# The last product of a Strassen-like matmul, reordered by pairs of column blocks

### What is the reference?

```python
# x: (8, 512, 2048) f32; adapter ids and lengths: one int per batch element
# L0: weight (16, 2048, 2048) f32, one adapter's matrix for each batch element
x = x + einsum('bsi,boi->bso', x, weight[adapter_ids])
# L1: masked mean over the last axis, a 5-tap convolution along the 512 rows, a gate
mask = arange(2048)[None, :] < length[:, None]
y = einsum('bet,bt->be', x, mask) / length[:, None]
yc = conv1d(y, conv_w, padding=2)              # along e
x = x + x * sigmoid(yc)[:, :, None]
```

### Which lines change?

Product 4 goes pair by pair: both row tiles of pair 0, then both of pair 1. VectorE takes pair 0's C21 sums out of PSUM for both row tiles; T4 is summed for pair 1 alone, and covers both row tiles (256 rows). In the small matmul the T4 sums become the stationary side (2 columns) and x moves (256 columns); the result lies along the row of two partitions, ScalarE copies it to SBUF, and two more matmuls (`turn_sums`) turn it into columns. The order of the last scalings and stores follows the pairs, and some of VectorE's work changes places.

```diff
     def finished_last(n, h):
-        return IN_ORDER + PAIRS * h + n + 1
+        return IN_ORDER + 2 * n + h + 1
...
-        T4_SUMS_AT = psum[:, V[0], 1, 0:CHUNKS]
+        T4_ROWS_AT = psum[:2, V[0], 1, :HALF]
+        T4_SUMS_AT = psum[:, V[0], 1, HALF:HALF + 2]
...
 
         ALL, EARLY, LATE = slice(0, P), slice(0, EDGE), slice(EDGE, P)
         ACT_PARTS = [(0, 0, ALL, chunks(0, 3), False), (0, 1, EARLY, chunks(0, 3), False),
+                     (1, 3, ALL, chunks(0, 0), True), (1, 3, ALL, chunks(1, 1), False),
                      (1, 2, ALL, chunks(0, 0), True), (1, 2, ALL, chunks(1, 1), False),
-                     (1, 3, ALL, chunks(1, 1), False), (1, 1, LATE, chunks(0, 3), False),
-                     (1, 3, ALL, chunks(0, 0), True)]
-        DVE_PARTS = [(1, 2, ALL, chunks(2, 2), True), (1, 2, ALL, chunks(3, 3), False),
-                     (1, 3, ALL, chunks(3, 3), False),
-                     (1, 3, ALL, chunks(2, 2), True)]
+                     (1, 1, LATE, chunks(0, 3), False)]
+        DVE_PARTS = [(1, 3, ALL, chunks(3, 3), False), (1, 2, ALL, chunks(3, 3), False),
+                     (1, 2, ALL, chunks(2, 2), True), (1, 3, ALL, chunks(2, 2), True)]
 
         def operands_of(opened, t, rows, cols, from_u):
 
...
             sp.wait_ge(scaled_act, 2)
             store(sp, 1, EARLY, chunks(0, 3))
             sp.wait_ge(scaled_act, 4)
-            sp.wait_ge(scaled_dve, 2)
-            store(sp, 2, ALL, chunks(0, 3))
-            sp.wait_ge(scaled_dve, 3)
+            store(sp, 3, ALL, chunks(0, 1))
+            sp.wait_ge(scaled_dve, 1)
             store(sp, 3, ALL, chunks(3, 3))
             sp.wait_ge(scaled_act, 6)
+            sp.wait_ge(scaled_dve, 3)
+            store(sp, 2, ALL, chunks(0, 3))
+            sp.wait_ge(scaled_act, 7)
             store(sp, 1, LATE, chunks(0, 3))
-            sp.wait_ge(scaled_act, 7)
-            store(sp, 3, ALL, chunks(0, 1))
             sp.wait_ge(scaled_dve, 4)
             store(sp, 3, ALL, chunks(2, 2))
             sp.wait_ge(stored, 16 * 7)
...
             scale(0)
             w_hi(1, 4, 3)
             scale(1)
-            act.wait_ge(t4_summed, PAIRS * KT)
-            nc.scalar.copy(t4_parts[:, :, 0, :], t4_sums[:, :, :]).then_inc(t4_rounded, 1)
+            act.wait_ge(t4_summed, KT)
+            nc.scalar.copy(t4_parts[:, :, 0], t4_sums[:, :]).then_inc(t4_rounded, 1)
+            act.wait_ge(t4_rows_summed, 1)
+            nc.scalar.copy(t4_rows[:, :], T4_ROWS_AT).then_inc(t4_rows_ready, 1)
             act.wait_ge(t4_sum_ready, 1)
             act.wait_ge(parts_cleared, 1)
-            nc.scalar.copy(part[:, ST - 1, CHUNKS:], T4_SUMS_AT).then_inc(t4_sum_read, 1)
+            nc.scalar.copy(part[:, 2:, CHUNKS + 1], T4_SUMS_AT).then_inc(t4_sum_read, 1)
             open_gate(1)
-            for k in range(2, 6):
+            act.wait_ge(unit_used, finished_last(0, 1))
+            for k in range(2, 7):
                 scale(k)
-            act.wait_ge(unit_used, finished_last(0, 1))
-            scale(6)
 
         @block.vector
         def _(dve):
...
             def sum_tile(n, c, t):
                 masked_sum(out_tile(n, c, t), 2 * n + c, part[:, t, 2 * n + c:2 * n + c + 1])
 
-            def sum_c21(n):
-                dve.wait_ge(unit_used, finished_last(n, 0))
-                masked_sum(psum[:, U[n], 0], 2 * n, part[:, 2, CHUNKS + n:CHUNKS + n + 1])
+            def sum_c21(h):
+                dve.wait_ge(unit_used, finished_last(0, h))
+                masked_sum(psum[:, U[0], h], 0, part[:, 2 + h, CHUNKS:CHUNKS + 1])
 
             def sum_u3(n, h):
 
                 dve.wait_ge(unit_used, finished(n, 7))
-                nc.vector.scalar_tensor_tensor(out=next_junk(), in0=psum[:, U[n], h], scalar=2.0 * h - 1.0,
-                                               in1=(in_c22, counted)[h][:, n, :], op0=ALU.mult, op1=ALU.mult,
+                nc.vector.scalar_tensor_tensor(out=next_junk(), in0=psum[:, U[n], h], scalar=2.0 * n - 1.0,
+                                               in1=(in_c22, counted)[n][:, n, :], op0=ALU.mult, op1=ALU.mult,
                                                accum_out=part[:, 2 + h, 2 * n:2 * n + 1]).then_inc(summed, 1)
                 sum_count[0] += 1
                 written()
 
-            def sum_t4(n, k):
-
+            def sum_t4(k):
+
+                n = 1
                 wait_operand(dve, n, "T4", k // 2)
                 nc.vector.scalar_tensor_tensor(out=next_junk(), in0=column[:, :], scalar=len_rel[:, 2 * n:2 * n + 1],
                                                in1=w_unit(n, "T4", k // 2)[:, k % 2 * ROWS:(k % 2 + 1) * ROWS],
-                                               op0=ALU.is_lt, op1=ALU.mult, accum_out=t4_sums[:, k, n:n + 1]
+                                               op0=ALU.is_lt, op1=ALU.mult, accum_out=t4_sums[:, k:k + 1]
                                                ).then_inc(t4_summed, 1)
                 t4_count[0] += 1
                 written()
...
             take_off_e6(0)
             lo_w(0, 7, 3)
             lo_w(1, 7, 0)
+            add_ident(1, "T3", 2)
+            add_ident(1, "T3", 3)
+            lo_w(1, 7, 1)
             dve.wait_ge(acc_read_dve, dve_read("e6_0"))
             sum_tile(0, 1, 0)
             sum_tile(0, 1, 1)
-            add_ident(1, "T3", 2)
-            add_ident(1, "T3", 3)
-            lo_w(1, 7, 1)
             lo_w(1, 7, 2)
             take_off_e6(1)
             lo_w(1, 7, 3)
             add_ident(0, "T4", 0)
             add_ident(0, "T4", 1)
-            lo_w(0, 4, 0)
-            lo_w(0, 4, 1)
             dve.wait_ge(acc_read_dve, dve_read("e6_1"))
             sum_tile(1, 1, 0)
             sum_tile(1, 1, 1)
             join_sums(slice(0, 2))
-            lo_w(0, 4, 2)
-            for k in range(4):
-                sum_t4(0, k)
-            lo_w(0, 4, 3)
-            for k in range(4, 6):
-                sum_t4(0, k)
+            for v in range(UNITS):
+                lo_w(0, 4, v)
+            for k in range(KT // 2):
+                sum_t4(k)
             lo_w(1, 4, 0)
             sum_u3(0, 0)
             sum_u3(0, 1)
             take_off_e7(0)
             lo_w(1, 4, 1)
-            for k in range(6, KT):
-                sum_t4(0, k)
-            for k in range(4):
-                sum_t4(1, k)
+            for k in range(KT // 2, KT):
+                sum_t4(k)
+            lo_w(1, 4, 2)
+            dve.wait_ge(t4_rounded, 1)
+            nc.vector.tensor_tensor(t4_parts[:, :, 1], t4_sums[:, :], t4_parts[:, :, 0].bitcast(F32),
+                                    ALU.subtract).then_inc(t4_split, 1)
+            lo_w(1, 4, 3)
             sum_u3(1, 0)
             sum_u3(1, 1)
             take_off_e7(1)
-            lo_w(1, 4, 2)
-            lo_w(1, 4, 3)
-            for k in range(4, KT):
-                sum_t4(1, k)
-            dve.wait_ge(t4_rounded, 1)
-            nc.vector.tensor_tensor(t4_parts[:, :, 1, :], t4_sums[:, :, :], t4_parts[:, :, 0, :].bitcast(F32),
-                                    ALU.subtract).then_inc(t4_split, 1)
             sum_c21(0)
             sum_c21(1)
             dve.wait_ge(t4_sum_read, 1)
             join_sums(slice(2, 4))
             dve.wait_ge(gate_ready, 2)
-            for k in range(3):
-                scale(k)
+            scale(0)
+            scale(1)
+            dve.wait_ge(unit_used, finished_last(1, 0))
+            scale(2)
             dve.wait_ge(unit_used, finished_last(1, 1))
             scale(3)
 
...
                 pe.wait_ge(t4_split, 1)
                 hi, lo = AREA[4]
                 for k in range(KT):
-                    rows = slice(k * HALF + P, k * HALF + 2 * P)
                     for area in (hi, lo):
-                        mm = nc.tensor.matmul(T4_SUMS_AT, xs[area][:, rows],
-                                              t4_parts[:, k].rearrange("p a n -> p (a n)"),
+                        mm = nc.tensor.matmul(T4_ROWS_AT, t4_parts[:, k, :], xs[area][:, k * HALF:(k + 1) * HALF],
                                               start=k == 0 and area == hi, stop=k == KT - 1 and area == lo,
                                               skip_group_check=True)
+                mm.then_inc(t4_rows_summed, 1)
+
+            def turn_sums():
+
+                pe.wait_ge(parts_cleared, 1)
+                pe.wait_ge(t4_rows_ready, 1)
+                for t in range(2):
+                    mm = nc.tensor.matmul(T4_SUMS_AT[:, t:t + 1], t4_rows[:, t * P:(t + 1) * P], ones[:, :], start=True,
+                                          stop=True, skip_group_check=True)
                 mm.then_inc(t4_sum_ready, 1)
 
             def convolve(k):
...
             pe.wait_ge(acc_read_dve, dve_read("e7_0"))
             for v in range(UNITS):
                 tile_unit(0, 0, v)
+            for v in range(UNITS):
+                tile_unit(0, 1, v)
+                if v == 1:
+                    sum_last_product()
```

(15 more changed lines are left out.)

### What did one profiled run look like?

The page is one execution under the profiler, slowest core; times in us unless marked ns, Lnnn a source line. Parts: engine busy times, 40 slices in busy tenths (PEclk is TensorE's granted clock), DMA queues, the critical chain, the costliest instruction groups (busy, mean ns, idle before and its releaser), DMA issues.

```text
span 173.5 us, 2441 instructions; the slowest of 8 cores (171.6 to 173.5 us)
## 1 busy us (share of the span) xinstructions
PE 166.4 (96%) x736; PEld 137.4 (79%) x736; DVE 133.3 (77%) x195; ACT 88.5 (51%) x93; POOL 48.4 (28%) x47
## 2 busy tenths in 40 slices
PE   4999999999999999999999999999999999999980
PEld 4878888888888888888888888888888888887860
DVE  2229677859897989999999899997799999934110
ACT  3247472843765344779456499542554390002800
POOL 3778984180211002014543494030000000000000
PEclk9999999999999999999999999999999999999997
DMA  4899999999999999999999999999999037000692
GB/s 91 276 265 324 289 302 349 337 336 315 236 213 213 215 298 340 312 274 215 212 219 195 217 213 213 212 212 212 212 219 213 17 164 259 0 4 0 282 183 79
DMA packets 6796, 37.90 MB, mean 218 GB/s; under 512 B 1152, under 2 KB 1152, under 8 KB 3072
## 3 DMA queue, kind: packets, MB, share of 16 engines
q0 software_dynamic: 5184, 32.51, 74.6%
q1 hardware_dynamic: 1600, 5.25, 10.5%
HBM read 29.36 MB, written 4.19 MB: 193 GB/s over the span
## 4 chain that ended last, share of the span: by engine, by line
PE 96%; POOL 1%; DVE 0%; issue 0%; DVEq 0%; POOLq 0%
PE psum L876 88%; PE psum L935 6%; PE psum L919 1%; PE psum L929 1%; PE psum L940 0%; DVE x L685 0%; POOL column L340 0%; POOL band L338 0%; POOL piece_f L333 0%; POOL unit_f L335 0%; DVEq L867 0%; POOLq L985 0%
## 5 line engine op out<-in xcount | busy, mean ns | idle before, releaser
L876 PE MATMUL psum<-ring_hi,xs 128*128 128x512 f32 x384 | 95.7, 390 | 0.0
L876 PEld LDWEIGHTS psum<-ring_hi,xs 128*128 128x128 f32 x384 | 71.9, 188 | 14.9
L437 ACT CAST ring_hi<-wblk 128x1024 fp32r<-128x1024 f32 x48 | 49.6, 1050 | 48.7 <-DMA wblk<-weight,piece_at 17.5
L598 DVE TENSOR_TENSOR ring_lo<-wblk,ring_hi 128x1024 fp32r<-128x1024 f32 x48 | 57.7, 1219 | 11.7 <-ACT ring_hi L437 8.9
L876 PE MATMUL psum<-ring_lo,xs 128*128 128x512 f32 x192 | 51.8, 389 | 0.0
L350 POOL DMA_INDIRECT wblk<-weight,piece_at x22 | 35.6, 1617 | 38.6 <-DVE ring_lo L598 24.7
L876 PEld LDWEIGHTS psum<-ring_lo,xs 128*128 128x128 f32 x192 | 36.0, 188 | 7.5
L876 PE MATMUL psum<-xs 128*128 128x512 f32 x96 | 22.5, 390 | 0.0
L876 PEld LDWEIGHTS psum<-xs 128*128 128x128 f32 x96 | 18.0, 188 | 3.7
L608 DVE TENSOR_TENSOR xs<-xs,xs 128x1024 fp32r<-128x1024 f32 x14 | 16.7, 1218 | 3.9 <-ACT xs L431 3.9
L431 ACT CAST xs<-xs 128x1024 fp32r<-128x1024 f32 x14 | 14.6, 1048 | 5.6 <-DMA xs<-x 3.1
(11 more groups left out here) (56 smaller groups left out, 52.3 us busy)
## 6 DMA issues: line engine op xcount, KB each, us to landing
wblk<-wblk POOLq DMA_DIRECT2D x4, 1024.0 KB, 13.6
xs<-x POOLq DMA_DIRECT2D x6, 512.0 KB, 19.2
out<-x SPq DMA_DIRECT2D x2, 1024.0 KB, 4.2
xs<-x SPq DMA_DIRECT2D x2, 512.0 KB, 4.4
out<-x SPq DMA_DIRECT2D x1, 768.0 KB, 4.3
out<-x SPq DMA_DIRECT2D x3, 256.0 KB, 5.4
out<-x SPq DMA_DIRECT2D x1, 512.0 KB, 7.1
wblk<-weight,piece_at POOLq DMA_INDIRECT x22, 23.6
```

The source lines that it names most:

```text
L437: nc.scalar.copy(hi_at(n, r, v), w_unit(n, OPERAND[r], v)).then_inc(hi_ready, 1)
L598: nc.vector.tensor_tensor(lo_at(n, r, v), w_unit(n, OPERAND[r], v), hi_at(n, r, v).bitcast(F32), ALU.subtract).then_inc(lo_ready, 1)
L876: mm = nc.tensor.matmul(psum[:, acc, h, :], xs[AREA[r][x_part]][:, rows], w[:, j * ROWS:(j + 1) * ROWS], start=first and j == 0, stop=last ...
```

### How fast was the old version?

| | |
|---|---|
| median of 3 runs | 175.27 us |
| profiled execution, its own time | 175.18 us |
| its span, first to last instruction | 173.5 us (cores 171.6 to 173.5) |
| TensorE busy | 166.4 us, 96% |
| TensorE weight loads (overlapped) | 137.4 us, 79% |
| VectorE busy | 133.3 us, 77% |
| ScalarE busy | 88.5 us, 51% |
| GpSimd busy | 48.4 us, 28% |
| chain that ended last | TensorE 96% of the span |

### What happened to the run time?

Change in run time: +0.40%.

| | before | after |
|---|---|---|
| median of 22 runs of each | 175.41 us | 176.16 us |
| ratio after / before | | 1.0040, 95% interval 1.0027 to 1.0053 |
| span of the profiled execution | 173.5 us | 174.9 us |
| granted TensorE clock, by core | 0.993 to 1.000 | 0.992 to 1.000 |
| VectorE busy | 133.3 us | 128.5 us |

A forecast was written before the change was run, and what follows sets the result against it. The prediction took TensorE to bound the kernel where the change acts. The sum's 0.15 and the turning matmuls' 0.44 made about +0.6 us, all on the path, with no added store delay; it forecast 175.8 us, range 174.9 to 176.9.

The forecast's parts named there:

- TensorE bounds product 4: Whole run: TensorE waits for another engine only once, 2.2 us at the start, so its product 4 instructions set the end.
- VectorE's 4.8 us of saved work: VectorE loses eight masked sums of T4, about 5 us, off the path because TensorE was not waiting for it.
- ScalarE's copy between the sum and the turning matmuls: In product 4, the copy between the two steps hides behind a TensorE unit of 1.4 us.
- the order of the units: Product 4 on TensorE: reordering its 16 units costs nothing by itself, with 96 matmuls either way.
- T4's sum with x moving: Product 4 on TensorE: 16 matmuls moving 256 columns take 1.85 us instead of 1.70, plus 0.15.
- the turning matmuls cost 0.44 us: Product 4 on TensorE: two new small fp32 matmuls, priced from the convolution's three at 0.66 us, cost 0.44.
- the convolution's wait: Convolution on TensorE: same hand-over after a masked sum, with one unit of cover, so its wait is unchanged.
- the moved 1 MB store: Final stores: row tile 2's 1 MB waits until about 164.4 instead of 161, drains by about 169, before the last store.
- the 164.4 forecast: Time in us when pair 1's first row tile, which the 1 MB store waits for, was expected; before, 161.
- The case feared for a slower end: Last store queues behind the moved 1 MB; end slips another 1 us, to 176.8; slower by over 0.5% had chance 0.33.

### Why was the prediction right, and which term was too small?

**The main cause.** The 0.75 us that the kernel lost (ratio 1.0040, interval 1.0027 to 1.0053) are in the main two tiny fp32 matmuls on TensorE, those that turn T4's row sums into columns: they hold 0.74 of the 0.87 us by which TensorE's part of product 4 grew. With them left out the changed kernel took 175.34 us, ratio 0.9996; with them added to the old kernel, and nothing else of the change, it took 176.21 us, ratio 1.0042.

**That TensorE bounds product 4: right.** The view of its waits lists none there before or after (one short wait is told below, with the convolution), and product 4 became 0.87 us longer on it, from 24.12 to 24.99 us, equally on all eight cores. VectorE's 4.8 us of saved work bought nothing, as forecast: the last step of T4's sums on VectorE starts at 143.30 us, and TensorE asks for it at 152.51. ScalarE's copy between the sum and the turning matmuls ends at 154.99, and they start at 155.86 behind a unit, so it was hidden as forecast.

**That the order of the units costs nothing by itself: right for TensorE.** With the pair order kept and the sum in its old form, product 4 took 24.19 us, 0.07 more than before.

**That T4's sum with x moving, instead of loaded as weights, costs 0.15 us more: right for the block, but not all of it stays.** The 16 matmuls went from 1.70 to 1.86 us, 0.116 each, which is half of the 0.231 us of a matmul with 512 columns, as worked out. That ruler was a little long: its 24 matmuls stood behind the convolution and held the slow start of the first; at the pace of the others, 1.36 us for six, the sum would come to 1.81, so the exact hit is partly luck. And behind the old form the next unit took 1.48 us instead of 1.36, and behind the new form, with no turning matmuls after it, 1.39: that restart is nearly gone. In pair order and without the turning matmuls, product 4 took 24.25 us with the new sum and 24.19 with the old one, 0.06 apart.

**That the turning matmuls cost 0.44 us: too small, the term that was mis-sized.** The forecast counted four instructions at the convolution's 0.11 each. Issued three times over, the eight further instructions cost 0.89 us, 0.11 each, so this price was right. Left out was the interruption: taking the pair out shortened product 4 by 0.74 us, and putting it into the old kernel lengthened it by 0.78. Some 0.3 us are paid once per interruption: about 0.1 at the end of the unit ahead, 0.1 in the block, and 0.13 in the unit behind (it took 1.49 us instead of 1.36 with the pair put into the old kernel). The convolution had shown this before the change: behind it four units took 5.55 us, where four at the pace of the others (1.36 each) make 5.44. The weight loads show where some of it is. Loads of the kernel after, around the turning matmuls:

```profile
152.28 1.94 PEld L919 LDWEIGHTS psum<-xs,t_parts 128*2 128x2 f32 x16
154.26 1.23 PEld L877 LDWEIGHTS psum<-xs 128*128 128x128 f32 x6
155.86 0.52 PEld L929 LDWEIGHTS psum<-ones,t_rows 2*128 2x128 f32 x4 [0.36 <-issue]
156.39 2.60 PEld L877 LDWEIGHTS psum<-xs 128*128 128x128 f32 x12
```

The first load of the sum starts at 152.28, 0.23 us ahead of its matmul (152.51). The first load of the turning matmuls starts at 155.86 and that of the unit behind them at 156.39, in both cases with the matmul itself: nothing is loaded ahead across either edge of the fp32 block. The Trainium skill, TensorE: Matmul & The Clock Gate, section "Step-by-step: what each phase is for", says that the engine pulls a weight load ahead of the matmuls in flight when the row groups do not conflict or when it goes to the background weight buffer. The trace agrees for the large matmuls, with the lead of 0.23 us; at the edges of the fp32 block it shows none. The number format is not needed for the slow start behind a block. In the kernel before, the sum's 16 fp32r matmuls (128 rows, 128 columns of weights, 4 moving columns) are followed by this load:

```profile
155.03 0.78 PEld L876 LDWEIGHTS psum<-ring_hi,xs 128*128 128x128 f32 x4
```

Its matmul starts at 155.06, so the lead is 0.03 us, and that unit took 1.48 us. Behind the new sum, with 256 moving columns, the lead is 0.11 us (154.26 to 154.37) and the unit took 1.39 with no turning matmuls behind it. So the slow start goes with the lost lead; what takes the lead away, and why the unit ahead of the block runs 0.1 us long, was not tried.

**That the convolution's wait is unchanged: right.** It starts 1.59 us after the start of the unit ahead of it (a unit at pace is 1.36) before the change, after it, and without the turning matmuls. Here TensorE most likely does wait for VectorE, though the view of waits lists none: the program makes the convolution wait for VectorE's row sums. VectorE's last reduction of the row sums and the convolution's first load, before and then after the change:

```profile
157.81 0.17 DVE L680 TENSOR_REDUCE sums<-part 128x2 f32<-128x16 f32 x1
158.10 0.74 PEld L929 LDWEIGHTS psum<-sums,band 128*128 128x128 f32 x6 [0.43 <-issue]
...
159.16 0.17 DVE L686 TENSOR_REDUCE sums<-part 128x2 f32<-128x16 f32 x1
159.45 0.74 PEld L937 LDWEIGHTS psum<-sums,band 128*128 128x128 f32 x6 [0.47 <-issue]
```

The load starts 0.12 us after the reduction ends in both, and 0.11 to 0.12 on every core of all six kernels profiled. The wait is small: of the 0.23 us over the unit's pace about 0.1 also stands ahead of the turning matmuls, whose operands are ready, which leaves an estimated 0.1, the same before and after. No run took VectorE's part away to show it.

**That the moved 1 MB store does not delay the last one: right.** From the start of the last scaling to the end of the span the profiled core took 4.81 us before and 4.83 after. The 1 MB store itself was issued at 165.46, 1.1 us later than the 164.4 forecast, which left out the 0.75 us scaling ahead of it; the last store was still issued at 170.89, right after its own scaling. The case feared for a slower end, 176.8 us through that queue, did not come.

**The sum.** Forecast were 0.15 + 0.44 = 0.59 us on TensorE; its timeline has 0.87 = 0.07 (order) + 0.06 (sum) + 0.74 (turning). The time rose by 0.75, between the two. The measured 176.16 us lies in the forecast range of 174.9 to 176.9, and 0.36 above the 175.8 forecast. That it came so near is partly luck: TensorE's extra work was 0.28 us more than forecast, and the time rose by 0.12 less than that work.

**What stays open.** The pair order with the old sum took 174.99 us, ratio 0.9975 (0.9957 to 0.9994), though product 4 was 0.07 us longer on TensorE than before. The three other kernels in pair order are below their TensorE difference as well, by 0.12 to 0.42 us, the one in the old order is not. So the pair order may give back a few tenths outside product 4, but this is not shown. Taken as the mean span of all eight cores over the same runs, instead of the slowest core, that kernel is 0.18 us below before (172.66 and 172.84, standard error of the difference 0.10), and the others are off their TensorE difference in both directions: -0.01 us without the turning matmuls, +1.62 with three times as many, +1.05 with them in the old kernel. The profiles cannot show it either: the start of the first product differs by 1 us between the cores of one run (11.67 to 12.73 us before, 11.30 to 14.06 with the turning matmuls in the old kernel), and so does the time from the last scaling's start to the end (3.61 to 4.82 us before, 3.73 to 4.86 after). No cause for it was tested.

### What carries over to other kernels?

On an engine that hardly waits, price a small side computation by what it does to the stream around it: here two fp32 matmuls with 2 rows and one moving column cost 0.74 us, 0.44 for their four instructions and 0.30 for breaking into a run of large matmuls. Read such prices in the trace from start to start, with the units ahead and behind included, and look for a similar block that is already there (here the convolution). Turning the roles in a matmul may leave its own time alike (1.70 and 1.86 us) and yet add a transposition behind it, and that is what has to pay.

### What did the runs show of the hardware beyond that?

- A small fp32 matmul appears as two instructions of 0.11 us each in a block (eight more of them took 0.89 us), though only one column moves.
- Sixteen fp32r matmuls with 128x128 weights and 2 or 4 moving columns take 1.70 us, 0.106 each, and with 2 columns of weights and 256 moving columns 1.86 us, 0.116 each. The moving side shrinks by a factor of 64 or more and the time by 9%: the first kind is not held by its moving columns.
- TensorE's work repeats to about 0.1 us between cores: from the first matmul of the first product to the first of product 4 it took 131.33 to 131.47 us on every core before the change, and product 4 within 0.06 us on all cores of a run. Differences of 0.1 us are readable in product 4, while whole runs scatter by 1 us.
